# Multiplications of the identity ahead of TensorE's waits for data, in the first and the last turns of a graph network kernel

## The chip, the cores and the metric

The kernel runs on one core of a Trainium2 chip. The metric is the device time of one execution in microseconds, lower is better. One core has five engines with a queue of instructions each: TensorE (PE; its weight loads are listed as PEld), VectorE (DVE), ScalarE (ACT), GpSimd (POOL) and SyncE (SP, which issues all DMAs here). They wait for one another by semaphores only.

## The reference

128 graphs of 128 nodes with 512 features go through four layers. Each layer is `x = x + layer(relu(layernorm(x)), adj)`, and no graph needs another.

```
# layer 0: one head, scores from h @ (W.T a1), h @ (W.T a2); values are h itself; elu
# layer 1: two attention layers (GAT): 512 -> 4 heads x 256, elu, then 1024 -> 512
# layer 2: one head, scores from two vectors, values are h itself
# layer 3: 8 heads of 64, values h @ W_proj; relu
scores = leaky_relu(source[:, None] + target[None, :], 0.2)   # masked by adj
out = softmax(scores) @ values
```

## The kernel before

Weights are loaded and split into a high and a low part once (setup, to about 57 us). Then a loop of 140 turns (`for step in range(G + SKEW)`, G = 128, SKEW = 12) is written out on each of the five engines. In a turn every engine does a piece of several graphs: graph `step - 2` is at the projection of layer 1 (L1a), `step - 3` at its attention, `step - 4` at L1b, `step - 8` at the projection of layer 3, `step - 9` at its scores, `step - 10` at its products. Turns 0 to 3 (fewer graphs than stages) and 128 to 139 (no new graph) are the ends. The order of the pieces in a turn is a list by hand, one for each engine; nothing is reordered when it runs.

TensorE's list for a turn begins: rest of the L1b projection, `turn_h3` (transposes of h[3] into bank_e[0]), `turn_prob_L1a`, `product_L3_last` (heads 4 to 7 into bank_e[1]), `turn_mask`, `turn_h1` (transposes of h[1] into bank_b[2]), the products of L1a, `product_L3_first` (heads 0 to 3 into bank_e[0]), and then the projections of L1a and L3, with the small layers' pieces between them. Pieces whose graph doesn't exist are left out.

A PSUM bank serves several pieces in turn. A piece therefore waits for two kinds of semaphores: for its data, and for the last reader of its bank. In full turns (`t.full`) the second kind is one or two semaphores; in the turns at the ends it is the whole list of the bank's readers. For bank_e[0] these are: `L3_hT_hi` (ScalarE has copied the transposes) and `L3_hT_lo` (VectorE has subtracted that copy from them), `st3_made` (VectorE has read the source scores), `xa_made` (ScalarE has copied the projected values into `xa`), `L3_recip` and `out_read` (VectorE has read a product). `g.made(1)` stands for all graphs before g, and `g.made(-2)` for those up to two after it: `product_L3_first` of graph `step - 10` waits for `L3_hT_lo` of graph `step - 8`, which was transposed into the same bank earlier in the turn.

VectorE's list for a turn has, in this order, the masked maxima of layer 3 (`most_L3`, L1329, after a DMA has spread the target scores), their rows for the next DMA, then `hT_lo_L3` (L1307), and later `recip_L3`, `result_L3` (L1363, L1372) and `rows_L3` (L1187). ScalarE's list has `values_L3` (L981, writes `xa`) shortly ahead of `hT_hi_L3` (L969).

Of the kernel before, what the change touches and what calls it, by code (L numbers as in the profile page):

```python
# [13 lines left out]
P = 128  # L14
# [6 lines left out]
class Graph:  # L21


    def __init__(self, i, graphs):
        self.i, self.graphs = i, graphs
        self.live = 0 <= i < graphs
# [13 lines left out]
class Turn:  # L40
    def __init__(self, graphs, step):
        self.graphs, self.step = graphs, step
        self.full = SKEW < step < graphs

    def graph(self, skew):
        return Graph(self.step - skew, self.graphs)


def build(nc, x, adj, a0_w, a0_a1, a0_a2, w1, b1, w2, b2, attn_src, attn_dst, attn_b, w_proj, b_att, ident_in,
          att1_in, att2_in, att3_in, out):  # L50
    G, N, D = x.shape
# [18 lines left out]
    with ExitStack() as ctx:  # L70
        def sb(name, shape, dt=F32):
            return ctx.enter_context(nc.sbuf_tensor(name, shape, dt))

        def psum(name, shape):
            return ctx.enter_context(nc.psum_tensor(name, shape, F32))
# [3 lines left out]
        def sem(name):  # L79
            if name not in sems:  # L80
                sems[name] = ctx.enter_context(nc.semaphore(name))
            return sems[name]
# [3 lines left out]
        identb = sb("identb", [P, P], BF16)  # L86
# [78 lines left out]
        bank_b = psum("bank_b", [P, 3, 512])  # L165
        bank_c = psum("bank_c", [P, 2, 512])
        bank_e = psum("bank_e", [P, 2, 512])
# [17 lines left out]
        ALL = len(w_chunks)  # L185
        units = [(n, q) for n in range(ALL) for q in range(2 if n < C else 1)]
        columns_done = [max(u for u, (m, _) in enumerate(units) if m == n) + 1 for n in range(ALL)]
        by_pool = [n for n in range(ALL) if n < C or n % 2 == 0]

# [172 lines left out]
        def _(pe):  # L362
            mm = nc.tensor.matmul
# [48 lines left out]
            chunk_ready(pe, ALL - 1)  # L412
            pe.wait_ge(sem("setup_pe"), 2)

            def to_columns(bank, src):
                for c in range(C):
                    last = nc.tensor.transpose(bank[:, c * P:(c + 1) * P], src[:, c * P:(c + 1) * P], ident[:])
                return last
# [82 lines left out]

            def turn_h1(t, g):
                if g.live:
                    pe.wait_ge(sem("h_made1"), g.made())
                    if t.full:
                        pe.wait_ge(sem("L1a_pT"), g.made(1))
                    else:
                        pe.wait_ge(sem("L1a_hT_hi"), g.made(1))
                        pe.wait_ge(sem("L1a_hT_lo"), g.made(1))
                        pe.wait_ge(sem("L1a_rows"), g.made(1))  # L510
                        pe.wait_ge(sem("xl_made"), g.made(1))
                        pe.wait_ge(sem("L1a_pT"), g.made(1))
                    to_columns(bank_b[:, 2, :], h[1]).then_inc(sem("L1a_hT"), 1)

            def project_L1a_last(t, g):
# [41 lines left out]

            def turn_prob_L1a(t, g):
                if g.live:
                    pe.wait_ge(sem("L1a_prob"), g.made())  # L560
                    if t.full:
                        pe.wait_ge(sem("L1a_rows"), g.made())
                        pe.wait_ge(sem("xl_made"), g.made())
                    else:
                        pe.wait_ge(sem("L1a_hT_hi"), g.made())
                        pe.wait_ge(sem("L1a_hT_lo"), g.made())
                        pe.wait_ge(sem("L1a_rows"), g.made())
                        pe.wait_ge(sem("xl_made"), g.made())
                        pe.wait_ge(sem("L1a_pT"), g.made(1))
                    for k in range(H1):  # L570
                        last = nc.tensor.transpose(bank_b[:, 2, k * P:(k + 1) * P], eB[:, k, :], ident[:])
                    last.then_inc(sem("L1a_turned"), 1)
# [84 lines left out]

            def turn_h3(t, g):
                if g.live:
                    pe.wait_ge(sem("h_made3"), g.made())  # L660
                    if t.full:
                        pe.wait_ge(sem("st3_made"), g.made(1))
                        pe.wait_ge(sem("xa_made"), g.made(1))
                    else:
                        pe.wait_ge(sem("L3_hT_hi"), g.made(1))
                        pe.wait_ge(sem("L3_hT_lo"), g.made(1))
                        pe.wait_ge(sem("st3_made"), g.made(1))
                        pe.wait_ge(sem("xa_made"), g.made(1))
                        pe.wait_ge(sem("L3_recip"), g.made(3))
                        pe.wait_ge(sem("out_read"), g.made(3))  # L670
                    to_columns(bank_e[:, 0, :], h[3]).then_inc(sem("L3_hT"), 1)

            def project_L3_last_high(t, g):
# [56 lines left out]
            def product_half_L3(g, i):  # L730
                for k in range(HB):
                    head = i * HB + k
                    last = mm(bank_e[:, i, k * KA:k * KA + NMIN], eT[:, head, :],  # L733
                              xa[:, g.slot(VR), head * KA:head * KA + NMIN], start=True, stop=True)
                last.then_inc(sem(f"L3_out{i}"), 1)

            def product_L3_first(t, g):
                if g.live:
                    pe.wait_ge(sem("L3_exp0"), g.made())
                    pe.wait_ge(sem("xa_made"), g.made())  # L740
                    if t.full:
                        pe.wait_ge(sem("L3_hT_hi"), g.made(-2))
                        pe.wait_ge(sem("L3_hT_lo"), g.made(-2))
                    else:
                        pe.wait_ge(sem("L3_hT_hi"), g.made(-2))
                        pe.wait_ge(sem("L3_hT_lo"), g.made(-2))
                        pe.wait_ge(sem("st3_made"), g.made(-1))
                        pe.wait_ge(sem("xa_made"), g.made(-1))
                        pe.wait_ge(sem("L3_recip"), g.made(1))
                        pe.wait_ge(sem("out_read"), g.made(1))  # L750
                    product_half_L3(g, 0)

            def product_L3_last(t, g):
                if g.live:
                    pe.wait_ge(sem("L3_exp1"), g.made())
                    pe.wait_ge(sem("xa_made"), g.made())
                    if t.full:
                        pe.wait_ge(sem("L3_rows"), g.made(-1))
                        pe.wait_ge(sem("tc3_made"), g.made(-1))
                        pe.wait_ge(sem("xa_made"), g.made(-1))  # L760
                    else:
                        pe.wait_ge(sem("L3_rows"), g.made(-1))
                        pe.wait_ge(sem("tc3_made"), g.made(-1))
                        pe.wait_ge(sem("xa_made"), g.made(-1))
                        pe.wait_ge(sem("L3_recip"), g.made(1))
                        pe.wait_ge(sem("out_read"), g.made(1))
                    product_half_L3(g, 1)

            for step in range(G + SKEW):
                t = Turn(G, step)  # L770
# [26 lines left out]
        def _(act):  # L797
            activation = nc.scalar.activation

            def high_columns(n):  # L800
                act.wait_ge(sem("wt_used"), columns_done[n])
                e_hi, _, e_src = w_parts(*w_chunks[n], n)[1]
                activation(e_hi, e_src, ACT.Copy).then_inc(sem("w_hi_columns"), 1)

            for n in range(ALL):
                act.wait_ge(sem(f"w_in{n % WR}"), 16 * (n // WR + 1))
                hi, _, src = w_parts(*w_chunks[n], n)[0]
                activation(hi, src, ACT.Copy).then_inc(sem("w_hi"), 1)
                if n:
                    high_columns(n - 1)  # L810
# [792 lines left out]
```

## Time and profile before

| | us |
|---|---|
| time, median of 3 runs (lowest, highest) | 3137.89 (3133.4, 3142.6) |
| the profiled execution | 3129.71 |
| its span, first to last instruction | 3127.9 |
| TensorE busy in it | 3003.7 (96%) |
| VectorE, ScalarE, GpSimd busy | 2609.3, 2359.7, 2168.7 |

A row of the timeline gives the start (us from the span's start), the time, the engine, the line of the kernel, the operation, its output and inputs by their names in the program, the shapes, and xN where N instructions were merged into the row. In brackets stands the idle time of the engine ahead of it and what ended that ("<-ACT xa" is ScalarE's write of `xa`; "issue" means that nothing the profile shows). A float32 product is listed as two matmuls. PEclk is the granted clock of TensorE as a share of the full one: 1.00 is 2.4 GHz, 0.50 is 1.2 GHz.

### The profile page before, as it was taken

The page shows a single profiled execution, that of the slowest core. Times are in us where ns is not written, and L with a number is a line of the kernel's source. Part 1 is how long each engine was busy: PE and PEld are TensorE (multiplying, and loading weights), DVE is VectorE, ACT ScalarE, POOL GpSimd, SP SyncE. Part 2 cuts the span into 40 slices and gives each one's busy share as a digit, 9 for nine tenths or more (in the row PEclk, how much of TensorE's full clock was granted, in tenths as well). Part 3 has the DMA queues.
Part 4 walks back from the last instruction along what each step waited for, and adds up shares of the span by engine and source line. Part 5 has one row for each costly group of instructions (what it writes and reads, how often), then busy time and mean ns, then how long its engine had stood idle before and what let it go on. Part 6 is the DMA issues. An engine that isn't in the chain of part 4 may idle for free. (4 is left out here: it accounts for less than half of the span.)

```text
span 3127.9 us, 79349 instructions
## 1 busy us (share of the span) xinstructions
PE 3003.7 (96%) x21120; PEld 2745.9 (88%) x21120; DVE 2609.3 (83%) x8121; ACT 2359.7 (75%) x6433; POOL 2168.7 (69%) x3214
## 2 busy tenths in 40 slices
PE   6799999999999999999999999999999999999985
PEld 5689999999899999999999999899999999999974
DVE  4478888888888888888888888888888888888863
ACT  2467878777777877878878788787787777778763
POOL 2357777777777777777777777777777777777754
PEclk7899999999999999999999999999999999999996
DMA  3113333333333334333333333433333333333333
GB/s 108 37 59 107 116 123 112 118 113 112 126 112 118 114 112 127 112 118 114 113 126 112 118 114 112 126 112 119 113 118 122 111 118 113 115 123 112 114 107 106
DMA packets 202679, 350.48 MB, mean 112 GB/s; under 512 B 51584, under 2 KB 117248, under 8 KB 185856
## 3 DMA queue, kind: packets, MB, share of 16 engines
q1 hardware_dynamic: 202240, 345.42, 34.4%
q8 instruction: 179, 2.93, 0.4%
q14 instruction: 260, 2.13, 0.2%
HBM read 309.69 MB, written 35.59 MB: 110 GB/s over the span
## 5 line engine op out<-in xcount | busy, mean ns | idle before, releaser
L1329 DVE CUSTOM_DVE_ANT_0 t_all_L<-t_all_L,mask 128x128 f32<-128x128 f32 x1024 | 477.0, 525 | 7.7 <-DMA t_all_L<-t_dram_L 7.0
L424 PE MATMUL bank_b<-w_hi,hT_hi 128*128 128x344 f32 x1536 | 469.0, 359 | 6.5 <-DVE g L1277 4.7
L424 PE MATMUL bank_c<-w_hi,g_hi 128*128 128x258 f32 x2048 | 415.0, 284 | 4.5 <-DVE x L1204 4.5
L424 PE MATMUL bank_c<-w_lo,g_hi 128*128 128x258 f32 x2048 | 414.5, 284 | 0.0
L424 PE MATMUL bank_b<-w_lo,hT_hi 128*128 128x344 f32 x1536 | 407.9, 320 | 0.0
L1439 POOL TENSOR_SCALAR rs<-mv 128x1 f32<-128x1 f32 x512 | 118.4, 231 | 382.0 <-DVE mv L1104 351.3
L996 ACT ACTIVATE eT<-eT,tc 128x128 f32<-128x128 f32 x1024 | 325.7, 390 | 53.2 <-POOL eT L1524 52.7
L424 PE MATMUL bank_b<-w_hi,hT_lo 128*128 128x344 f32 x1536 | 357.9, 327 | 0.0
L424 PE MATMUL bank_c<-w_hi,g_lo 128*128 128x258 f32 x2048 | 353.1, 284 | 0.0
L424 PE MATMUL bank_e<-w_hi,hT_hi 128*128 128x264 f32 x1024 | 342.1, 349 | 4.8 <-DVE out_sb L1372 4.8
L1441 POOL TENSOR_TENSOR rs<-rs,nhalf 128x1 f32<-128x1 f32 x512 | 308.6, 603 | 42.7
L1530 POOL TENSOR_TENSOR eT<-eT,shift_all 128x512 f32<-128x512 f32 x256 | 335.0, 1309 | 3.4 <-ACT eT L996 3.4
L424 PEld LDWEIGHTS bank_b<-w_hi,hT_hi 128*128 128x128 f32 x1536 | 278.0, 189 | 67.5 <-issue 67.2
L424 PEld LDWEIGHTS bank_c<-w_hi,g_hi 128*128 128x128 f32 x2048 | 320.3, 190 | 8.7 <-issue 8.5
L1514 POOL TENSOR_TENSOR g_lo<-g,g_hi 128x512 fp32r<-128x512 f32 x128 | 166.1, 1297 | 223.0 <-ACT g_hi L949 223.0
L733 PE MATMUL bank_e<-xa,eT 128*128 128x96 f32 x2048 | 281.6, 282 | 40.6 <-ACT eT L1003 17.2
L424 PEld LDWEIGHTS bank_c<-w_lo,g_hi 128*128 128x128 f32 x2048 | 318.1, 190 | 0.0
L816 ACT ACTIVATE h<-x,rs 128x512 f32<-128x512 f32 x384 | 309.3, 806 | 8.4 <-PE bank_a L499 4.6
L733 PEld LDWEIGHTS bank_e<-xa,eT 128*128 128x128 f32 x2048 | 256.5, 197 | 60.8 <-issue 42.5
L1524 POOL TENSOR_TENSOR eT<-shift_all,mask_flat_turned 128x512 f32<-128x512 f32 x256 | 298.4, 1167 | 16.5 <-DMA shift_all<-shift_dram 16.5
L424 PEld LDWEIGHTS bank_c<-w_hi,g_lo 128*128 128x128 f32 x2048 | 292.3, 190 | 0.0
L424 PE MATMUL bank_e<-w_lo,hT_hi 128*128 128x264 f32 x1024 | 279.3, 287 | 0.0
(173 smaller groups left out, 8672.3 us busy)
## 6 DMA issues: line engine op xcount, KB each, us to landing
shift_all<-shift_dram SPq DMA_DIRECT2D x128, 1024.0 KB, 5.3
t_all_L<-t_dram_L SPq DMA_DIRECT2D x128, 512.0 KB, 4.1
x_in<-in_x SPq DMA_DIRECT2D x128, 256.0 KB, 2.6
t_all_L1a<-t_dram_L1a SPq DMA_DIRECT2D x128, 256.0 KB, 3.4
out<-out_sb SPq DMA_DIRECT2D x128, 256.0 KB, 2.7
t_all_L<-t_dram_L SPq DMA_DIRECT2D x256, 64.0 KB, 3.2
adj_in<-in_adj SPq DMA_DIRECT2D x128, 64.0 KB, 2.5
t_dram_L1a<-t_rows_L1a SPq DMA_DIRECT2D x512, 0.5 KB
```

The source lines that it names most:

```text
L424: last = mm(bank[:, 0:width], a[:, c * P:(c + 1) * P], w[:, c, b * width:(b + 1) * width], start=(first and c == chunks[0] and n == 0), st ...
L733: last = mm(bank_e[:, i, k * KA:k * KA + NMIN], eT[:, head, :], xa[:, g.slot(VR), head * KA:head * KA + NMIN], start=True, stop=True)
L816: activation(h[layer][:], src, ACT.Relu, bias=rs[layer][:, 2:3], scale=rs[layer][:, 1:2])\
L996: last = activation(eT[:, k, :], eT[:, k, :], ACT.Prelu, bias=tc3[:, k:k + 1], alpha=SLOPE)
L1329: last = nc.vector.tensor_tensor_reduce(t_all["L3"][:, k, :], t_all["L3"][:, k, :], mask[:, g.slot(MR), :], 1.0, -3.0e38, ALU.add, ALU.max ...
L1439: ts(v, mv[layer][:, 1:2], EPS, None, ALU.add).then_inc(sem(f"rs_made{layer}"), 1)
L1441: tt(r, v, nhalf[:], ALU.pow).then_inc(sem(f"rs_made{layer}"), 1)
L1514: tt(g_lo[:, half, :], g1[:, half, :], g_hi[:, half, :].bitcast(F32), ALU.subtract)\
L1524: tt(eT[:, half, :], shift_all[:, half, :], m, ALU.add).then_inc(sem(f"L3_masked{i}"), 1)
L1530: tt(eT[:, half, :], eT[:, half, :], shift_all[:, H3 + i * HB:H3 + (i + 1) * HB, :], ALU.subtract)\
```

## The change

A new function issues `count` matmuls of the bf16 identity with itself (128 x 128 columns) into the first 128 columns of a bank that the next piece will overwrite. It is called in `turn_h1` (24) and `turn_prob_L1a` (80) in turns 0 to 3, and in `turn_h3` (24), `product_L3_first` (20) and `product_L3_last` (20, and 120 for the last graph) in turns from 128 on. In these five functions the wait for data is moved from ahead of the waits for the bank to behind them, and the new matmuls stand between the two. In full turns no matmul is added. Nothing changes on the other engines. By graphs that exist, the calls are: `turn_h1` in turns 2 and 3, `turn_prob_L1a` in turn 3, `turn_h3` in turns 128 to 135, the two products in turns 128 to 137: 820 matmuls in all.

```diff
+        self.filling, self.draining = step < 4, step >= graphs
...
+            def keep_busy(bank, count):
+                for _ in range(count):
+                    mm(bank[:, 0:P], identb[:], identb[:], start=True, stop=True)
...
             def turn_h1(t, g):
                 if g.live:
-                    pe.wait_ge(sem("h_made1"), g.made())
                     if t.full:
...
+                    if t.filling:
+                        keep_busy(bank_b[:, 2, :], 24)
+                    pe.wait_ge(sem("h_made1"), g.made())
                     to_columns(bank_b[:, 2, :], h[1]).then_inc(sem("L1a_hT"), 1)
...
             def turn_prob_L1a(t, g):
                 if g.live:
-                    pe.wait_ge(sem("L1a_prob"), g.made())
...
+                    if t.filling:
+                        keep_busy(bank_b[:, 2, :], 80 if g.i == 0 else 8)
+                    pe.wait_ge(sem("L1a_prob"), g.made())
...
             def turn_h3(t, g):
                 if g.live:
-                    pe.wait_ge(sem("h_made3"), g.made())
...
+                    if t.draining:
+                        keep_busy(bank_e[:, 0, :], 24)
+                    pe.wait_ge(sem("h_made3"), g.made())
...
             def product_L3_first(t, g):
                 if g.live:
-                    pe.wait_ge(sem("L3_exp0"), g.made())
-                    pe.wait_ge(sem("xa_made"), g.made())
...
+                    if t.draining:
+                        keep_busy(bank_e[:, 0, :], 20)
+                    pe.wait_ge(sem("L3_exp0"), g.made())
+                    pe.wait_ge(sem("xa_made"), g.made())
                     product_half_L3(g, 0)

             def product_L3_last(t, g):
                 if g.live:
-                    pe.wait_ge(sem("L3_exp1"), g.made())
-                    pe.wait_ge(sem("xa_made"), g.made())
...
+                    if t.draining:
+                        keep_busy(bank_e[:, 1, :], 120 if g.i == G - 1 else 20)
+                    pe.wait_ge(sem("L3_exp1"), g.made())
+                    pe.wait_ge(sem("xa_made"), g.made())
                     product_half_L3(g, 1)
```

TensorE in turn 3, before: from layer 0's product of the turn before to the first products of L1a (`eB` are the probabilities, `mask_loop` a mask; the semaphores that a row waits for stand in brackets).

```order
L471 MATMUL bank_a<-h,pT_L 128x512 [waits L2_pT,x1_made,x3_made,L0_pT,flat_copied,mask_copied]
L571 MATMUL bank_b<-ident,eB 128x128 [waits L1a_rows,xl_made,L1a_hT_lo,L1a_pT,L1a_hT_hi,L1a_prob]
L571 MATMUL bank_b<-ident,eB 128x128 x3
L442 MATMUL bank_a<-identb,mask_loop 128x128 [waits L2_pT,x1_made,x3_made,L0_pT,flat_copied,mask_copied,masks_made]
L417 MATMUL bank_b<-ident,h 128x128 [waits L1a_rows,xl_made,L1a_hT_lo,L1a_pT,L1a_hT_hi,h_made1]
L417 MATMUL bank_b<-ident,h 128x128 x3
L577 MATMUL bank_b<-pTB,xl 128x128 [waits elu_exp0,g_made_first,xl_made,L1a_pT]
L577 MATMUL bank_b<-pTB,xl 128x128 x3
```

The same place now (`identb` is the bf16 identity).

```order
L477 MATMUL bank_a<-h,pT_L 128x512 [waits L2_pT,x1_made,x3_made,L0_pT,flat_copied,mask_copied]
L419 MATMUL bank_b<-identb 128x128 [waits xl_made,L1a_rows,L1a_pT,L1a_hT_lo,L1a_hT_hi]
L419 MATMUL bank_b<-identb 128x128 x79
L581 MATMUL bank_b<-ident,eB 128x128 [waits L1a_prob]
L581 MATMUL bank_b<-ident,eB 128x128 x3
L448 MATMUL bank_a<-identb,mask_loop 128x128 [waits L2_pT,x1_made,x3_made,L0_pT,flat_copied,mask_copied,masks_made]
L419 MATMUL bank_b<-identb 128x128 [waits xl_made,L1a_rows,L1a_pT,L1a_hT_lo,L1a_hT_hi]
L419 MATMUL bank_b<-identb 128x128 x23
L423 MATMUL bank_b<-ident,h 128x128 [waits h_made1]
L423 MATMUL bank_b<-ident,h 128x128 x3
L587 MATMUL bank_b<-pTB,xl 128x128 [waits elu_exp0,g_made_first,xl_made,L1a_pT]
```

The waits for bank_b[2] (`xl_made`, `L1a_rows` and so on) have moved to the first of the new matmuls, and the transposes wait for `L1a_prob` and `h_made1` alone.

TensorE in turn 135, before: from the transposes of h[3] of the last graph to the first matmul of its projection (`xa` are values, `eT` exponentials).

```order
L417 MATMUL bank_e<-ident,h 128x128 [waits xa_made,st3_made,L3_recip,L3_hT_lo,out_read,L3_hT_hi,h_made3]
L417 MATMUL bank_e<-ident,h 128x128 x3
L733 MATMUL bank_e<-xa,eT 128x96 [waits xa_made,tc3_made,L3_recip,L3_rows,out_read,L3_exp1]
L733 MATMUL bank_e<-xa,eT 128x96 x3
L733 MATMUL bank_e<-xa,eT 128x96 [waits st3_made,xa_made,L3_hT_lo,L3_recip,L3_hT_hi,out_read,L3_exp0]
L733 MATMUL bank_e<-xa,eT 128x96 x3
L727 MATMUL bank_a<-identb,mask 128x128 [waits L2_pT,x1_made,x3_made,L0_pT,flat_copied,mask_copied,mask_made]
L424 MATMUL bank_e<-w_hi,hT_hi 128x264 [waits xa_made,L3_recip,tc3_made,out_read,L3_rows,L3_hT_hi]
```

The same place now.

```order
L419 MATMUL bank_e<-identb 128x128 [waits xa_made,L3_recip,st3_made,out_read,L3_hT_lo,L3_hT_hi]
L419 MATMUL bank_e<-identb 128x128 x23
L423 MATMUL bank_e<-ident,h 128x128 [waits h_made3]
L423 MATMUL bank_e<-ident,h 128x128 x3
L419 MATMUL bank_e<-identb 128x128 [waits L3_recip,xa_made,out_read,tc3_made,L3_rows]
L419 MATMUL bank_e<-identb 128x128 x19
L745 MATMUL bank_e<-xa,eT 128x96 [waits xa_made,L3_exp1]
L745 MATMUL bank_e<-xa,eT 128x96 x3
L419 MATMUL bank_e<-identb 128x128 [waits xa_made,L3_recip,st3_made,out_read,L3_hT_lo,L3_hT_hi]
L419 MATMUL bank_e<-identb 128x128 x19
L745 MATMUL bank_e<-xa,eT 128x96 [waits xa_made,L3_exp0]
L745 MATMUL bank_e<-xa,eT 128x96 x3
```

Each of the three pieces has its matmuls of the identity between the waits for the bank's readers and the wait for data (`h_made3`, `L3_exp1`, `L3_exp0`).

## Rows read from the trace of the kernel before

**Rows 1.** The page: the span, and the granted clock in 40 slices.
```profile
span 3127.9 us, 79349 instructions
...
PEclk7899999999999999999999999999999999999996
```

**Rows 2.** Windows: us, busy time (instructions) of each engine, PEclk, DMA share, GB/s.
```profile
2960.00:2980.00 20.00, 19.86 (x140) 18.14 (x139) 15.58 (x47) 14.95 (x45) 12.16 (x19) 1.00 0.34 115
...
3080.00:3100.00 20.00, 12.65 (x63) 11.76 (x62) 4.82 (x28) 6.20 (x18) 8.31 (x7) 0.63 0.32 107
```

**Rows 3.** Timeline of TensorE, turns 130 to 132.
```profile
3003.83 0.63 PE L417 MATMUL bank_e<-ident,h 128*128 128x128 f32 x4 [1.06 <-ACT xa L981]
...
3008.13 1.10 PE L733 MATMUL bank_e<-xa,eT 128*128 128x96 f32 x8 [0.50 <-issue]
...
3014.19 0.33 PE L643 MATMUL bank_c<-ident,p_L1b 128*128 128x128 f32 x1 [0.75 <-ACT p_L1b L853]
3015.05 1.12 PE L655 MATMUL bank_c<-xl,pT_L1b 128*128 128x512 f32 x2 [0.54 <-ACT pT_L1b L859]
...
3025.95 1.10 PE L733 MATMUL bank_e<-xa,eT 128*128 128x96 f32 x8 [1.03 <-ACT eT L1003]
...
3032.38 0.33 PE L643 MATMUL bank_c<-ident,p_L1b 128*128 128x128 f32 x1 [1.13 <-ACT p_L1b L853]
3033.24 1.83 PE L655 MATMUL bank_c<-xl,pT_L1b 128*128 128x512 f32 x2 [0.54 <-ACT pT_L1b L859]
...
3039.18 0.63 PE L417 MATMUL bank_e<-ident,h 128*128 128x128 f32 x4 [1.74 <-ACT xa L981]
```

**Rows 4.** Timeline of TensorE: first and last of eleven even starts, two widths.
```profile
122.40 0.32 PE L424 MATMUL bank_b<-w_lo,hT_hi 128*128 128x344 f32 x1
...
123.97 0.32 PE L424 MATMUL bank_b<-w_hi,hT_lo 128*128 128x344 f32 x1
...
3016.14 0.28 PE L424 MATMUL bank_e<-w_lo,hT_hi 128*128 128x264 f32 x1
...
3017.36 0.29 PE L424 MATMUL bank_e<-w_hi,hT_lo 128*128 128x264 f32 x1
```

**Rows 5.** Timeline of all engines, turns 134 and 135.
```profile
3075.12 1.99 PE L733 MATMUL bank_e<-xa,eT 128*128 128x96 f32 x8 [3.38 <-issue]
...
3086.63 1.08 PE L417 MATMUL bank_e<-ident,h 128*128 128x128 f32 x4 [3.81 <-ACT xa L981]
...
3087.75 0.60 ACT L969 ACTIVATE hT_hi<-bank_e 128x512 fp32r<-128x512 f32 x1 [0.96 <-PE bank_e L417]
...
3090.11 0.67 DVE L1307 TENSOR_TENSOR hT_lo<-bank_e,hT_hi 128x512 fp32r<-128x512 f32 x1
...
3091.09 1.99 PE L733 MATMUL bank_e<-xa,eT 128*128 128x96 f32 x8 [1.72 <-issue]
```

**Rows 6.** Timeline of TensorE, turn 137.
```profile
3119.30 3.73 PE L733 MATMUL bank_e<-xa,eT 128*128 128x96 f32 x16 [12.65 <-ACT eT L1003]
```

**Rows 7.** Timeline of TensorE and VectorE, turns 2 to 4.
```profile
78.38 1.12 PE L417 MATMUL bank_b<-ident,h 128*128 128x128 f32 x4 [3.59 <-ACT h L816]
...
89.03 1.23 DVE L1259 TENSOR_TENSOR xl<-bank_b,b_row 128x1032 f32<-128x1032 f32 x1 [3.05 <-PE bank_b L424]
...
96.97 1.11 PE L571 MATMUL bank_b<-ident,eB 128*128 128x128 f32 x4 [7.38 <-POOL eB L1507]
...
99.74 3.62 PE L577 MATMUL bank_b<-pTB,xl 128*128 128x128 f32 x16
...
120.33 1.95 PE L577 MATMUL bank_b<-pTB,xl 128*128 128x128 f32 x16
```

**Rows 8.** Windows of one us in turn 3.
```profile
93.00:94.00 1.00, 0.00 (x0) 0.00 (x0) 0.79 (x2) 0.24 (x2) 0.37 (x2) 1.00 0.00 0
...
96.00:97.00 1.00, 0.03 (x1) 0.03 (x1) 0.00 (x0) 0.29 (x1) 0.92 (x2) 0.50 0.00 0
...
104.00:105.00 1.00, 1.00 (x5) 1.00 (x5) 0.00 (x0) 0.97 (x3) 0.00 (x0) 0.56 0.00 0
```

## The prediction

> **What bounds the kernel now.** The page first: the span is 3127.9 us, and the granted clock is at 9 or more tenths but for the first two slices and the last, which has 6 [rows 1]. So the change can act on some hundred us at each end. The windows of the end come next. In turns 128 and 129, up to 3003.8, TensorE is full: the first of two windows there has 19.86 of 20 us busy at clock 1.00, while VectorE has 15.58. In the last turns it is busy 12.65 of 20 us at clock 0.63 [rows 2]. TensorE's timeline then shows what ends its idle time. I count turns by the transposes of h[3] (L417 into bank_e): the last, at 3086.63, is graph 127 in turn 135.
>
> Two things are to be seen there. First, all the long idle stretches ahead of these transposes end with ScalarE's `xa` (1.06, 1.74 and 3.81 us) [rows 3, 5]. `xa_made` is no data for the transposes; it frees the bank. Second, the product of heads 0 to 3 in turn 135 starts at 3091.09 after 1.72 us of idle, and what ends just ahead of it is `hT_lo` of VectorE, 3090.11 + 0.67 = 3090.78 [rows 5]. That too frees bank_e[0]. The same product waited 3.38 us in turn 134 in the same way. The fillers stand behind these waits, since they write the bank: here they don't fill the idle time, they follow it.
>
> From about turn 132 the end runs on a loop: product of heads 0 to 3, reciprocal and result on VectorE, projection of the last columns, rows of targets, two DMAs, the masked maxima, `hT_lo`, and the next product. Its length is 3091.09 - 3075.12 = 15.97 us [rows 5].
>
> **The cost of one filler.** No row shows a stream of bf16 matmuls of 128 columns. At full rate, eleven matmuls of 264 columns start 0.122 us apart (1.22 over 10), eleven of 344 columns 0.157 (1.57 over 10) [rows 4]. The slope is 0.035 over 80 columns, so 128 columns come to 0.122 - 136 x 0.00044 = 0.062 us. By columns alone it is 0.122 x 128/264 = 0.059, the lower bound; the upper one is 0.122, if a weight load and a matmul can't go faster than any pair here does. I take 0.062, the line through both rows, and twice that (0.124) at half rate, since the product of four heads takes 1.99 us at the lower level and 1.10 at the upper one [rows 3, 5].
> The Trainium skill, "TensorE: Matmul & The Clock Gate", section "Back-to-back issue gap", gives about 81 ns for each pair of weight load and matmul at 128 columns; no run here shows it. By it the four turns below would cost 64 x 0.081 x 4 = 20.7 us instead of 15.9, and the kernel would come out near 3150.
>
> **Turns 128 to 131.** Each gets 24 + 20 + 20 = 64 fillers, 4.0 us (3.8 to 7.8). TensorE was full or nearly so, so they lie on the path: 15.9 us for four turns (15.1 to 31.2). From this goes idle time that other chains end and that TensorE, being later, no longer has: 0.50, 0.75, 1.03 and 1.13, together 3.4 us [rows 3]. The two waits for `xa`, 1.06 and 1.74, hang on matmuls that are late too; I take half of the 2.8 (bounds 0 and all). In turn 131 the fillers take the place of pauses after which the clock had dropped: the product of layer 1b took 1.83 us there against 1.12 one turn before [rows 3], 0.7 less, and the twelve matmuls behind it save up to 12 x 0.122 = 1.5, of which I take 1.0. Sum: 15.9 - 3.4 - 1.4 - 1.7 = +9.4 us. From 132 on the chain starts from where TensorE has come to, so nothing later takes this back.
>
> **Turns 132 to 135.** In the loop, the product saves 0.9 and the twelve matmuls of the projection 1.5 if all run at full rate, and the 20 fillers ahead of the product cost 1.2: -1.2 a turn at best. The 24 fillers ahead of the transposes come after 3.81 us of idle, so most likely at half rate: 3.0 us. In turn 135 the transposes ended at 3087.71, `hT_hi` at 3088.35 and `hT_lo` began at 3090.11 [rows 5], so 1.76 us hide them, and `hT_lo` is 1.2 late. The two cancel: 0 for the four turns. Bounds: -4.8 (24 at full rate, 1.5, hidden) and, all at half rate, 4 x (2.5 + 1.2) = +14.8.
>
> **The last turn.** The 120 fillers take 7.4 us at full rate in an idle stretch of 12.65 [rows 6]; if they begin once the results before are read, they hide. The two products behind them take 3.73; after, 2 x 1.1 and 20 fillers of 1.2 between them, 3.4: -0.3 (+2.5 at half rate).
>
> **The start.** In turn 2, 24 fillers lie in 3.59 us of idle [rows 7] and cost nothing even at half rate (3.0 us); whether the clock rises by them is open, I take 0, and the bounds are 0 and -2.4 (half of the transposes, 0.5, and 1.9 of twelve matmuls at 0.157). In turn 3 the 80 begin when `xl` is made (89.03 + 1.23 = 90.3) and take 5.0, to 95.3, ahead of 96.97 when the data come [rows 7]. At 93 us the clock is still 1.00 and by 96 it is 0.50 with no matmul between [rows 8]: here fillers do keep it. The products of layer 1a go from 3.62 to 1.95 (-1.7) [rows 7], two sets of transposes each save half of 1.1 less the drain, 0.45 (-0.9), and about half of the twelve matmuls behind run at half rate until 104.5 [rows 8] (-0.9). The 24 fillers ahead of h[1]'s transposes follow ScalarE's copy that frees the bank: +1.5. Sum -2.0 (bounds -4.4 and, at 0.122 each, +2.5).
>
> **Sum.** +9.4 + 0 - 0.3 - 2.0 = +7.1 us on the profiled execution's 3129.7 (3127.9 and 1.8 around it). That run lies 8.2 below the median of the three timed ones, 3137.9; on the median the forecast is 3145.
>
> **Rivals.**
> Fillers at 0.122 us. Turns 128 to 131 cost 31.2 - 3.4 - 1.4 - 0.7 = 25.7, `hT_lo` late 1.2 in four turns 4.8, the end 2.0 (120 take 14.6, past the 12.65) and 0.9, the start 2.5: +36, 3174. For it: no pair in the trace starts faster than 0.12. Against: these all load or stream four-byte values, and their spacing grows with columns.
> The clock doesn't answer to fillers, so none of the savings comes: 15.9 - 3.4 - 1.4, 2.5 for each of four turns, 4.5 at the end, 6 at the start (80 take 9.9): +32, 3170. Against: the plain matmul in other turns holds it.
> Faster: the bank is free well before the data, so the fillers hide, and every turn runs at full rate: -4.4 at the start, -2.4 in each of four turns, -1.7 in turn 131, -1.5 at the end, against 8.0 in turns 128 and 129: -9, 3129. It decides if free banks precede data by 1.2 us or more in turns 130 to 135. For it: the first turns are so built [rows 7]. Against: the waits for `xa` and `hT_lo`.
> The Trainium skill, "TensorE: Matmul & The Clock Gate", speaks for this rival: in its section "HAM oscillation — how this bites in real kernels" idle gaps between bursts of matmuls bring the half rate back, and closing the gaps is the remedy; the trace agrees on the drop (1.00 to 0.50 with no matmul between).
> No change: fillers at 0.059, both `xa` waits absorbed, the loop shorter by 1.2 a turn: 15.1 - 3.4 - 2.8 - 2.2 = 6.7, less 4.8, 0.3 and 2.0: about 0, 3137.
>
> **Chances.** About 0.3% (9.4 us) can be told from no change. My forecast, +2 to +14 (3140 to 3152), 0.52: 0.27 of it within 0.3%, 0.25 above. No change 0.24. Fillers at 0.122: 0.10; no answer of the clock: 0.04. Faster 0.10. So faster 0.10, same 0.51, slower 0.39. The range, 3133 to 3160, leaves out the two costly rivals (0.14) and the better part of the faster one (0.06).
>
> **What would show it.** The transposes of turn 130, at 3003.83 before, should start about 7 us later (8.0 less a wait for `xa`), without what the start gives; the fillers' rows should stand 0.06 apart at clock 1.00. In turns 132 to 135 the idle time before the fillers' first row should still end with `xa` or stand right behind `hT_lo`, and the loop should stay within 1.5 us of 16. Products of layer 1a in turn 3 should take about 2 us. The forecast is wrong if turns 128 and 129 don't grow by the fillers, or if the loop falls to 14 us.

## The result, and the profile after

The changed kernel takes 3150.51 us (median of 8 runs, 3148.35 to 3157.52), the kernel before in the same session 3139.77 (8 runs, 3132.27 to 3145.16). The ratio is 1.0039, with a 95% interval of 1.0024 to 1.0053: slower by 10.7 us between the medians and 12.2 by the ratio (7.5 to 16.6), where +7.1 was forecast. It lies inside the range, just above what can be told from no change, and the forecast itself lies just below the interval.

The profiled execution has a span 18.9 us longer. The trace says where: setup -0.3; from the first matmul of turn 1 to the first product of layer 1a in turn 4, 50.10 became 49.63 (-0.5); the full turns from there to turn 128 grew from 2837.4 to 2843.1 (+5.7); and from turn 128 to the end 170.18 became 184.06 (+13.9). In the full turns the change adds no matmul, it only moves waits; in the eight executions of the experiments they take 2844.8 to 2854.3 with the same instructions as the changed kernel. So below I compare the two stretches that have new matmuls, called the start (50.10 before) and the end (170.18 before), and not whole spans.

The page of the changed kernel has the last slice at 8 tenths of the clock where it had 6 [rows 1]:

```profile
span 3146.8 us, 80986 instructions
...
PEclk7999999999999999999999999999999999999998
```

The windows of the end (us, then busy time and count of PE, PEld, DVE, ACT and POOL, granted clock, DMA share, GB/s):

```profile
2960.00:2980.00 20.00, 19.99 (x187) 19.19 (x186) 14.48 (x54) 13.04 (x36) 9.55 (x17) 1.00 0.29 106
...
3080.00:3100.00 20.00, 15.38 (x141) 14.02 (x140) 7.20 (x34) 6.92 (x17) 8.96 (x10) 0.91 0.40 142
```

Beside [rows 2] the second one looks like success: clock 0.91 instead of 0.63, TensorE busier. But the same microseconds now hold earlier turns. The stretch from turn 132 to the end, of the kernel before and of the changed one, compares the same work:

```profile
3039.18:3127.90 88.72, 47.83 (x219) 41.98 (x219) 27.94 (x146) 29.51 (x77) 36.60 (x40) 0.60 0.32 108
...
3055.05:3146.80 91.75, 64.72 (x655) 61.06 (x655) 26.26 (x136) 29.42 (x77) 36.56 (x40) 0.83 0.32 105
```

The clock does rise, from 0.60 to 0.83, and the stretch is 3.0 us longer all the same. TensorE's timeline (columns as in [rows 3]) shows why:

```profile
2962.74 1.50 PE L419 MATMUL bank_e<-identb 128*128 128x128 bf16 x24
2964.08 0.61 PE L423 MATMUL bank_e<-ident,h 128*128 128x128 f32 x4
...
2988.90 1.50 PE L419 MATMUL bank_e<-identb 128*128 128x128 bf16 x24
...
3014.89 1.50 PE L419 MATMUL bank_e<-identb 128*128 128x128 bf16 x24 [0.73 <-ACT xa L997]
...
3028.12 0.33 PE L653 MATMUL bank_c<-ident,p_L1b 128*128 128x128 f32 x1 [0.75 <-ACT p_L1b L869]
...
3048.05 0.33 PE L653 MATMUL bank_c<-ident,p_L1b 128*128 128x128 f32 x1 [0.45 <-ACT p_L1b L869]
3048.91 1.13 PE L665 MATMUL bank_c<-xl,pT_L1b 128*128 128x512 f32 x2 [0.54 <-ACT pT_L1b L875]
...
3055.05 2.72 PE L419 MATMUL bank_e<-identb 128*128 128x128 bf16 x24 [3.56 <-ACT xa L997]
...
3058.42 2.27 PE L419 MATMUL bank_e<-identb 128*128 128x128 bf16 x20
3060.53 1.08 PE L745 MATMUL bank_e<-xa,eT 128*128 128x96 f32 x8
3061.45 1.28 PE L419 MATMUL bank_e<-identb 128*128 128x128 bf16 x20
3062.57 1.08 PE L745 MATMUL bank_e<-xa,eT 128*128 128x96 f32 x8
```

Three things are to be seen. In turns 128 and 129 the fillers stand in a queue that is never idle. In turns 130 and 132 the idle time still ends with `xa` and the fillers come behind it. And in turn 132 three pieces that took 3.34 us from the transposes to the product of heads 0 to 3 now take 7.52 (3055.05 to 3062.57), with two of the three filler groups at half rate (24 in 2.52 us, 20 in 2.11, from start to next start).

From one turn's first row in bank_e[0] to the next, turns 128 to 131 grew by 3.2, 2.8, 2.9 and 1.9 us: 81.46 became 92.31 over the four (+10.85). From turn 132 to the end 88.72 became 91.75 (+3.0).

### The profile page after: what moved, and what is told of

The parts are those of the page before. It is cut to its first block and busy times, and to the rows that moved or that the text cites. A ratio compares the mean times of both kernels' runs of the same rounds, so it can differ in the third digit from the quotient of the medians.

```text
span 3146.8 us, 80986 instructions
## 1 busy us (share of the span) xinstructions
PE 3038.5 (97%) x21940; PEld 2781.5 (88%) x21940; DVE 2609.9 (83%) x8121; ACT 2363.9 (75%) x6433; POOL 2165.3 (69%) x3214
## 5 line engine op out<-in xcount | busy, mean ns | idle before, releaser
L745 PE MATMUL bank_e<-xa,eT 128*128 128x96 f32 x2048 | 275.3, 278 | 19.5 <-issue 11.7
```

## The experiments

"Four turns" is the stretch of turns 128 to 131 (81.46 before, 92.31 after), "late" that from turn 132 to the end (88.72 and 91.75), "start" as above (50.10 and 49.63). A single execution of one kernel doesn't give the spread of a stretch; four kernels without fillers in the late turns have "late" at 87.9 to 88.7, six without fillers up to turn 132's first row have "four turns" at 81.0 to 83.1, and six without fillers at the start have "start" at 48.7 to 50.3 (the kernel before is among each). Differences inside these spreads can't be told from none.

**Only the moved waits, no filler.**

```diff
-                    if t.filling:
-                        keep_busy(bank_b[:, 2, :], 24)
...
-                    if t.draining:
-                        keep_busy(bank_e[:, 0, :], 24)
```

(and so for the other three calls)

> The waits stand in the new order and no filler is issued. Two stretches are read in the trace, since full turns differ by some us between executions: the start (span's start to the first product of layer 1a in turn 4: 120.33 us before, 119.60 after) and the end (first instruction of the transposes of h[3] in turn 128, or of their fillers, to the span's end: 170.2 before, 184.1 after). Theory (fillers on TensorE's path at the end cost the time): start 120.3, end 170.2, time within 3 us of before. Rival (the moved waits, or code that lies elsewhere, cost it): end or full turns several us longer with no filler in them, time up by 5 to 10 us.

Measured: ratio 0.9991 (0.9982 to 1.0001), 3145.91 beside 3148.32. Four turns 81.01, late 88.37, start 50.29. The order of the waits costs nothing; what the change costs are the fillers.

**Only the fillers of the start** (the three calls in turns from 128 on removed).

> Fillers in turns 2 and 3 alone. Theory: the start is 119.6 (0.7 us shorter than before), the end 170.2, the time 0.7 us lower, which timing can't tell from none. Rival (the prediction's own term): the start is 2.0 us shorter, 118.3, and the 0.7 of the changed kernel was a chance of that execution.

Measured: ratio 0.9995 (0.9986 to 1.0004); four turns 83.08, late 88.07, start 48.59. That is -1.5, between the two theories, but the start alone varies by 1.6 us among kernels without fillers there (48.73 is the shortest), so neither theory is decided. In the changed kernel's own execution the same instructions gave only -0.5. The changed kernel's TensorE in turns 2 and 3:

```profile
74.50 2.72 PE L419 MATMUL bank_b<-identb 128*128 128x128 bf16 x24
...
89.95 4.63 PE L419 MATMUL bank_b<-identb 128*128 128x128 bf16 x80 [0.93 <-DVE xl L1275]
96.31 0.66 PE L581 MATMUL bank_b<-ident,eB 128*128 128x128 f32 x4 [1.74 <-POOL eB L1523]
...
97.75 2.72 PE L419 MATMUL bank_b<-identb 128*128 128x128 bf16 x24 [0.72 <-ACT pTB L944]
100.26 1.03 PE L423 MATMUL bank_b<-ident,h 128*128 128x128 f32 x4
101.11 1.97 PE L587 MATMUL bank_b<-pTB,xl 128*128 128x128 f32 x16
```

and in the kernel with the start alone, turn 3:

```profile
101.13 1.50 PE L419 MATMUL bank_b<-identb 128*128 128x128 bf16 x24 [0.72 <-ACT pTB L938]
102.47 0.61 PE L423 MATMUL bank_b<-ident,h 128*128 128x128 f32 x4
102.91 1.95 PE L587 MATMUL bank_b<-pTB,xl 128*128 128x128 f32 x16
```

The 80 are hidden, as forecast, and the transposes behind them are at full rate (0.66 instead of 1.11 [rows 7]). The products of layer 1a take 1.97 instead of 3.62 [rows 7], but that is not the 80 alone: in a kernel further below, with the 80 and without the 24, they took 3.54. The 24 behind ScalarE's copy stand on the path in both executions, and they run at full rate in one and at half in the other (1.34 or 2.51 us), which is the largest single difference between the two.

**Only the fillers of turns 128 to 131.**

```diff
-        self.filling, self.draining = step < 4, step >= graphs
+        self.filling, self.draining = False, graphs <= step < graphs + 4
```

> Fillers in turns 128 to 131 alone, 64 in each. Theory: at 0.056 us a filler they take 14.3, of which some 4 fall in idle time: turn 128's transposes to those of turn 132 take 92 us (81.5 before, 92.3 after), the end about 180.5, the time about +10. Rival (the later turns' fillers, not these, carry the loss): 84 and an end of 173.

Measured: ratio 1.0027 (1.0018 to 1.0036), four turns 92.56, late 87.85. These 256 fillers are +11.1 in the trace, nearly the whole loss, and nothing gives them back later.

**Only the fillers from turn 132 on.**

```diff
-        self.filling, self.draining = step < 4, step >= graphs
+        self.filling, self.draining = False, step >= graphs + 4
```

> Fillers in turns 132 to 137 alone, with 120 in the last. Theory: they cost about what the full rate gives back: the end takes 170 to 174, about 3 us over before, since they stand behind the waits for xa. Rival (keeping the clock up pays where TensorE has idle time, and only the full turns spoil it): the end is 167 or less, 3 us or more under before.

Measured: ratio 1.0015 (1.0005 to 1.0026), four turns 81.49, late 92.40, so +3.7. They don't pay, though they raise the clock of that stretch from 0.60 to 0.86. The next two issue one group of them each; the 20 ahead of heads 4 to 7 and the 120 were not tried alone.

**Of these, only the 24 ahead of the transposes of h[3].**

> In turns 132 to 135 only the 24 fillers ahead of the transposes of h[3], behind the waits for the bank; none ahead of the products, none at the start. From the first instruction of turn 132 to the end: 88.7 us before, 92.4 with all late fillers. Theory (TensorE runs 24 fillers, transposes, products in one row after xa, and the row is the path): these 24 take 2.6 us at half rate, so from the first filler to the product of heads 0 to 3 it is about 1 us longer a turn than before where the idle time ahead of that product was below 2.6 (three of four turns), and the stretch is 89 to 91. Rival (the 20 ahead of the first product carry the loss, these are hidden behind VectorE's maxima): the stretch stays within 0.5 of 88.4 or falls.

Measured: 3143.04 (one run; the kernel before 3140.5), four turns 82.16, late 87.64. My theory (89 to 91) missed; no cost shows. All engines in turn 133:

```profile
3070.41 2.72 PE L419 MATMUL bank_e<-identb 128*128 128x128 bf16 x24 [7.15 <-ACT xa L989]
...
3073.77 2.96 PE L741 MATMUL bank_e<-xa,eT 128*128 128x96 f32 x16
...
3074.64 0.69 DVE L1315 TENSOR_TENSOR hT_lo<-bank_e,hT_hi 128x512 fp32r<-128x512 f32 x1 [1.85 <-ACT hT_hi L977]
```

Here they run at half rate and make `hT_lo` wait, by 1.85 us. But the two products behind them take 2.96 us, where two at half rate would take 4 (2 x 1.99 [rows 5]), and so give back a good 1 us of it.

**Of these, only the 20 ahead of the product of heads 0 to 3.**

> In turns 132 to 137 only the 20 fillers ahead of the product of heads 0 to 3, behind the wait for hT_lo. Theory: they lie on the loop of 16 us at 1.1 us at full rate and 2.1 at half; the clock before them is mostly at half, so each of four turns gets up to 2 us longer, less what the projection then saves (up to 1.5): the stretch from turn 132 to the end is 89 to 92. Rival (they warm the projection enough to pay): 87 or less.

Measured: 3143.52 (one run), four turns 81.78, late 95.10: +6.4, worse than the 89 to 92 expected. TensorE in turn 134 and at the very end:

```profile
3085.36 2.29 PE L419 MATMUL bank_e<-identb 128*128 128x128 bf16 x20 [4.28 <-issue]
3087.45 1.93 PE L739 MATMUL bank_e<-xa,eT 128*128 128x96 f32 x8
...
3130.95 1.99 PE L739 MATMUL bank_e<-xa,eT 128*128 128x96 f32 x8 [11.23 <-ACT eT L1011]
3132.74 2.34 PE L419 MATMUL bank_e<-identb 128*128 128x128 bf16 x20
3134.87 1.97 PE L739 MATMUL bank_e<-xa,eT 128*128 128x96 f32 x8
```

In the turns up to 135 they come behind idle time that ends with `hT_lo`, run wholly at half rate, end as the product begins, and the product is at half rate all the same: 2.1 us a turn for nothing. From product to product the loop grew by 1.2, 1.8 and 0.5 us.

**Fillers ahead of the waits for the bank.** They go into a bank that is free then (bank_b), so that they fill idle time; turns 128 to 130 get none, and turn 3 loses the 24.

```diff
-        self.filling, self.draining = step < 4, step >= graphs
+        self.filling, self.draining = step < 4, step >= graphs + 3
...
-                    if t.filling:
+                    if t.step == 2:
...
+                    if t.draining:
+                        keep_busy(bank_b[:, 2, :], 24)
...
+                    if t.draining and g.i < G - 2:
+                        keep_busy(bank_b[:, 1, :], 12)
...
+                    if t.draining and g.i >= G - 2:
+                        keep_busy(bank_b[:, 2, :], 180 if g.i == G - 1 else 50)
```

(those behind the waits in these three pieces are taken out)

> In turns 131 to 135, 24 fillers ahead of the transposes and 12 ahead of the product of heads 0 to 3 go into a bank of layer 1 that has no reader any more, and stand ahead of all waits of that piece; in turns 136 and 137, 50 and 180 ahead of the product of heads 4 to 7 in the same way; none in turns 128 to 130. At the start the 80 and, in turn 2, the 24. Theory (fillers cost what follows a wait on the path and give what the full rate saves): they lie in the idle time, so the products and projections run at full rate at no cost: up to 2.4 us a turn in 132 to 135 and 1.6 in the last, the end takes 160 to 167 us (170.2 before), the start is 1.5 to 3 shorter, the time 5 to 10 us under before. Rival (the end's loop is held by VectorE, ScalarE and the DMAs, so TensorE's rate doesn't matter there): the end stays at 169 to 171.

Measured: 3135.03 beside 3140.5, ratio 0.9983 (0.9973 to 0.9993). Late 83.69 (-5.0), start 47.97 (-2.1), four turns 83.69 (+2.2; in turn 131 the 24 and 12 fillers stand in a queue that has no idle time ahead of them); the end together, 167.4, is just above the 160 to 167 expected, and 2.0 us under the shortest of three ends without fillers (169.4 to 171.2). TensorE in turn 3, ahead of the transposes of turn 135 and at the very end:

```profile
98.27 3.54 PE L587 MATMUL bank_b<-pTB,xl 128*128 128x128 f32 x16
...
3086.10 1.51 PE L419 MATMUL bank_b<-identb 128*128 128x128 bf16 x24
3091.14 0.63 PE L423 MATMUL bank_e<-ident,h 128*128 128x128 f32 x4 [3.53 <-issue]
...
3110.03 11.31 PE L419 MATMUL bank_b<-identb 128*128 128x128 bf16 x180
3123.19 2.33 PE L745 MATMUL bank_e<-xa,eT 128*128 128x96 f32 x16 [1.84 <-ACT eT L1019]
```

The wait now stands behind the fillers, none of them lies between the wait and the data's use, and the last two products take 2.33 instead of 3.73 [rows 6]. The start's products are at half rate here (3.54), so its -2.1 does not come from them.

**More of the same:** 64 instead of 24, 100 instead of 50, 96 instead of 80 in turn 3, 12 ahead of the waits of `turn_h1` in turn 3, from turn 132 on only.

> As the run before, but the fillers are sized to the idle time that its trace shows: from turn 132 on 64 (not 24) ahead of the transposes, where 4.1 to 5.7 us lie between the end of the projection and the transposes; 12 ahead of the product of heads 0 to 3; 100 and 180 in turns 136 and 137; none in turn 131. At the start 96 (not 80), and 12 into an unused bank ahead of the transposes of h[1] in turn 3. Theory (fillers in free banks cost nothing as long as they end before the wait does, and what remained at half rate there now runs at full): the stretch from turn 132 to the end falls from 83.7 to 79 to 82, the end from 167.4 to 161 to 165, the time to 6 to 11 us under before. Rival (the loop is by now held by the DMAs and VectorE): the stretch stays at 83 to 85.

Measured: 3138.43 beside 3148.89, ratio 0.9969 (0.9957 to 0.9980), -9.7 us by the ratio. Late 84.89, four turns 83.86, start 47.43 (-2.7). The late stretch came out as the rival had it, and the end together, 168.75, missed the 161 to 165 expected. The time lies in the theory's range, but the two stretches give only -4.1 of it in the trace, so that agreement is not shown to come from the fillers. TensorE and VectorE in turn 134:

```profile
3077.01 3.75 PE L419 MATMUL bank_b<-identb 128*128 128x128 bf16 x64
...
3081.59 1.09 PE L747 MATMUL bank_e<-xa,eT 128*128 128x96 f32 x8
...
3082.08 0.29 DVE L1347 CUSTOM_DVE_ANT_0 t_all_L<-t_all_L,mask 128x128 f32<-128x128 f32 x1 [2.07 <-DMA t_all_L<-t_dram_L]
...
3084.50 0.66 DVE L1325 TENSOR_TENSOR hT_lo<-bank_e,hT_hi 128x512 fp32r<-128x512 f32 x1
...
3085.26 1.74 PE L747 MATMUL bank_e<-xa,eT 128*128 128x96 f32 x8 [1.92 <-issue]
```

The product of heads 4 to 7 is at full rate, but that of heads 0 to 3 waits for `hT_lo`, this for the masked maxima ahead of it on VectorE, and these for the DMA: in this turn the loop (15.2, 16.0, 15.6 us from turn to turn) is held there and not by TensorE. In turn 132 the 64 were too many: `xa` is written at 3049.97, and the transposes start at 3052.01, behind the last filler. Before, they started 0.36 us after `xa`, so some 1.7 us of the four turns' 83.86 is the fillers' cost. Whether this kernel is better than the one before it stays open: the intervals overlap, and its end is the longer one in the trace by 1.4 us. Both change counts, turns and the start along with the place of the fillers. The nearest pair on the place alone is the fillers from turn 132 on, behind the bank's waits (end 173.89) and ahead of them (168.75), and there the counts differ too.

## Why the prediction was right, and where its terms were off

The forecast +7.1 and the measured +10.7 agree in sign and cause. Term by term the trace has more: +10.85, +3.0 and -0.5 make +13.4 for the two stretches, and every term had been put too low.

- **The mechanism was right.** Fillers that write the bank stand behind the waits for it. The long idle stretches that ended with `xa` are still there and end with `xa`: in the waits of TensorE from 2960 us on (engine, line, releaser: us in all, times, longest)

```profile
PE bank_e L419 <- ACT xa L997: 15.3, 5, 4.5
```

where before six such waits held 12.2 us, one of them 0.39 us in turn 128.

- **Price of a filler:** taken as 0.062 us, measured 0.056 at full rate (24 in 1.34, 2962.74 to 2964.08) and 0.105 at half. So the four turns' 256 are 14.3 us, not 15.9, and the rival with 0.122 falls. Its argument misread the trace: pairs closer than 0.12 were there, since four float32 transposes start 0.11 apart (102.47 to 102.91 in the experiment with the start alone, and the same in the kernel before).
  The 0.081 that the prediction quotes from the Trainium skill, "TensorE: Matmul & The Clock Gate", section "Back-to-back issue gap", is not what this case shows either: the measured 0.056 decides.
- **Turns 128 to 131: +9.4 forecast, +10.85 measured** (+11.1 alone). The four short waits, forecast to vanish with 3.4 us, gave back 2.2: of those ahead of layer 1b the 0.75 in turn 130 is still whole, and 0.45 is left of the 1.13 in turn 131. The clock in turn 131 gave 1.6 (from layer 1b's product to the end of the projection 4.20 became 2.58), as the forecast's 1.7 had it. Some 0.2 us a turn was not traced. The transposes of turn 130 came 12.4 us later (3016.23); 5.0 of it came in with turn 128, and the 7.4 left fit the 7 that was named.
- **The term that had the wrong sign** is "half of the waits for `xa`", -1.4. The one in turn 130 fell from 1.06 to 0.73, but that in turn 132 grew from 1.74 to 3.56, so it is +1.5. The changed kernel's timeline of VectorE and ScalarE behind that product in turn 131:

```profile
3049.60 1.64 DVE L1161 CUSTOM_DVE_ANT_0 product<-h,t_row 128x512 bf16<-128x512 f32 x1
...
3051.68 0.75 DVE L1220 SCALAR_TENSOR_TENSOR x<-bank_c,sum_L1b,x 128x512 f32<-128x512 f32 x1
3052.47 1.29 DVE L1113 BATCH_NORM_STATS2 bn<-x 128x6 f32<-128x512 f32 x2
...
3053.74 0.15 DVE L1331 COPY tc<-bank_e 128x8 f32<-128x8 f32 x1
...
3054.09 0.60 ACT L997 ACTIVATE xa<-bank_e 128x512 f32<-128x512 f32 x1 [2.09 <-DVE tc L1331]
```

  The product of layer 1b did fall from 1.83 to 1.13, as forecast, and TensorE was done sooner. But `xa` waits for `tc`, which stands on VectorE behind the residual of layer 1b, and that behind its work on another graph: from layer 1b's product to the next transposes it is 6.14 us (3048.91 to 3055.05), before 5.94 (3033.24 to 3039.18). What the clock gave TensorE in this turn turned into a longer wait. I had read `xa` as hanging on matmuls; here it hangs on VectorE's order.
- **Turns 132 to 135: the step "The two cancel: 0" failed.** With the last turns they measured +3.0 (alone +3.7). I put the cost on the 24, at half rate, and the gain on the 20. The runs show otherwise: the 24 alone cost nothing that shows (87.6 beside 87.9 to 88.7), the 20 ahead of heads 0 to 3 alone cost 6.4. Each alone is one execution; 6.4 is far outside the spread of 0.9. In the changed kernel the way from the first row after `xa` to that product grew by 4.2, 3.2, 1.4 and 2.1 us in the four turns, and the shorter way from the product to the next turn gave back 3.0, 2.2 and 1.6; from the last of these products to the end it is 1.1 less. The changed kernel's timeline of all engines in turn 135:

```profile
3104.49 2.41 PE L419 MATMUL bank_e<-identb 128*128 128x128 bf16 x24 [4.45 <-ACT xa L997]
...
3107.55 1.63 PE L419 MATMUL bank_e<-identb 128*128 128x128 bf16 x20
...
3108.42 0.69 DVE L1323 TENSOR_TENSOR hT_lo<-bank_e,hT_hi 128x512 fp32r<-128x512 f32 x1 [1.04 <-ACT hT_hi L985]
...
3109.94 1.28 PE L419 MATMUL bank_e<-identb 128*128 128x128 bf16 x20
...
3111.06 1.08 PE L745 MATMUL bank_e<-xa,eT 128*128 128x96 f32 x8
```

  VectorE does wait 1.04 us ahead of `hT_lo` here, as forecast 1.2 (2.99, 0.54 and nothing in the three turns before). Once it is done, at 3109.11, TensorE still has the product of heads 4 to 7 and the second 20 ahead of this product. The sum left out the 20 ahead of heads 4 to 7 in these turns: they, too, lie between `xa` and the product. The loop stayed within the named 1.5 us of 16 from turn 132 on (16.76, 15.26, 16.47); from turn 131 to 132 it was 20.24.
- **The last turn: -0.3 forecast, +0.8 measured.** TensorE's timeline of the changed kernel:

```profile
3128.12 6.80 PE L419 MATMUL bank_e<-identb 128*128 128x128 bf16 x119 [1.13 <-DVE out_sb L1388]
...
3137.40 1.13 PE L745 MATMUL bank_e<-xa,eT 128*128 128x96 f32 x8 [1.82 <-ACT eT L1019]
3138.37 1.76 PE L419 MATMUL bank_e<-identb 128*128 128x128 bf16 x20
3139.92 1.97 PE L745 MATMUL bank_e<-xa,eT 128*128 128x96 f32 x8
```

  The 120 hide, as forecast, and the first product takes 1.13. But the clock falls again in the 20 behind it (granted 1.00 in the first product, 0.50 in the second), and the second takes 1.97.
- **The start: -2.0 forecast, -0.5 and -1.5 measured** in two executions of the same instructions. Six kernels without fillers there spread from 48.7 to 50.3, so that the start gained anything in this kernel is not shown. The 24 behind ScalarE's copy were priced at full rate, 1.5; in the changed kernel's execution they took 2.5.
- **The rivals.** "Faster" asked for free banks 1.2 us ahead of the data; in turns 130 to 135 the bank is what comes last, so it fell. With the fillers moved ahead of that wait, in the last two experiments, the kernel did get faster, by 5 and 10 us by the ratios, of which the traces show 4.9 and 4.1 in the two stretches. That the clock doesn't answer is refuted by 0.83 against 0.60 from turn 132 on. "No change" asked that both waits for `xa` be absorbed and the loop shorten by 1.2 a turn: they grew by 1.5 together, and the loop stayed.

## What to carry to other kernels

Work that is to fill a wait must stand ahead of that wait in its engine's queue, and so must not need what the wait is for: find by name which semaphore ends the idle time, and if it is the bank's, write another bank. It must also end before the wait does: in the last experiment's turn 132 it outlasted it, by some 1.7 us. In a stretch where the engine is full such work is pure cost (64 at 0.056 us a turn here), and a higher granted clock is no gain by itself: ask who receives the time, since behind VectorE's order of work (turn 131) or a DMA (the last experiment) it became a longer wait here.

## What the runs showed of the hardware

- A weight load and a bf16 matmul of 128 columns go at 0.056 us in a stream at full rate and 0.105 at half; float32 pairs of the same kernel start 0.11 (128 columns) and 0.122 (264 columns) apart at full rate.
- Fillers don't make the rate sure. The same 24 took 2.72 in one execution and 1.50 in another; after 120 of them and 1.82 us of idle one product took 1.13 and the next one, 20 fillers later, 1.97.
- The full turns took 2837 to 2854 us over ten executions; nine of them have identical instructions there (2843 to 2854), and the kernel before has only its waits in another order. This spread is as large as the effect under study, so stretches were compared.
